# First stage of a fused attention kernel: PSUM operands for VectorE, feature halves added by TensorE, first head's loads moved into the stage

## The diff under test

In the first stage the mean and the variance are taken by two products each, added up in PSUM, where GpSimd used to add the two feature halves first. The reciprocal deviation is written to PSUM, and the normalisation reads it there. elu + 1 is formed as max(q + b + 1, exp(-relu(-(q + b)))), with its first operand read from PSUM; the rotated values are multiplied and added in place in PSUM, and are held there until their second part has been split off. hT has one buffer instead of two. The order of calls on every engine is new. The buffers of the attention's operands are made before the first stage; within it, after turns 2, 4 and 6, three quarters of head 0's K and both first Q chunks are loaded, and the attention stage loads only the last quarter. In the attention stage kf and kr have semaphores of their own, and at a change of head kf is loaded as soon as the denominators have been taken.

```diff
+    def load(self, sp, dst, f, of_k, row, col, n, done):
+        rows = self.parts[:, 2 * (2 * f + of_k):2 * (2 * f + of_k) + 2].rearrange("t m p n -> t (m p) n")
+        at = 0
+        for i, group in enumerate((3, 2, 1)):
+            if of_k:
+                src = rows[i:i + 1, ds(row, E), ds(col, n)].broadcast_to([group, E, n])
+            else:
+                src = rows[0:group, ds(row, E), ds(col, n)]
+            sp.dma_start(dst[at:at + group * E], src).then_inc(done, 16)
+            at += group * E
+
+    def load_q(self, sp, row, col, slot):
+        self.load(sp, self.qf[:, slot], 0, 0, row, col, CH, self.q_loaded[slot])
+        self.load(sp, self.qr[:, slot], 1, 0, row, col, CH, self.q_loaded[slot])
+
+    def load_kf(self, sp, row, p):
+        at = p * self.KCOLS
+        self.load(sp, self.kf[:, at:at + self.KCOLS], 0, 1, row, at, self.KCOLS, self.kf_loaded[p])
+
+    def load_kr(self, sp, row, p):
+        at = p * self.KCOLS
+        self.load(sp, self.kr[:, at:at + self.KCOLS], 1, 1, row, at, self.KCOLS, self.kr_loaded[p])
...
+            load_x(2)
             for i in range(NC):
-                load_x(i + 2)
+                load_x(i + 3)
                 store(i, 0, PLAIN)
...
+                if i >= 2 and i % 2 == 0:
+                    for n in range(NPART):
+                        for name in NAME:
+                            sp.wait_ge(s[f"stored{n + 1}_{name}"], 16 * i)
+                    head_buffers.load_kf(sp, 0, i // 2 - 1)
+                    head_buffers.load_kr(sp, 0, i // 2 - 1)
+                    if i <= 4:
+                        head_buffers.load_q(sp, 0, (i // 2 - 1) * CH, i // 2 - 1)
...
-            def sum_x(i):
-                if there(i):
-                    pool.wait_ge(s["xT_kept"], i + 1)
-                    if i:
-                        pool.wait_ge(s["mean_done"], i)
-                    nc.gpsimd.tensor_tensor(hsum[:], xT[:, 0, i * CH:(i + 1) * CH], xT[:, 1, i * CH:(i + 1) * CH], ALU.add).then_inc(s["hsum_ready"], 1)
...
             def turn(i):
-                part3(i - 1, PLAIN, 1)
-                sum_x(i + 1)
-                part3(i - 1, ROT, 0)
                 part3(i - 1, ROT, 1)
-                sum_squares(i + 1)
                 rest_plain(i, 0)
+                part3(i, ROT, 0)
                 rest_plain(i, 1)
                 part3(i, PLAIN, 0)
-
-            for i in range(-1, NC + 1):
+                part3(i, PLAIN, 1)
+
+            for i in range(-2, NC + 1):
...
             def mean(i):
                 if there(i):
-                    pe.wait_ge(s["hsum_ready"], i + 1)
+                    pe.wait_ge(s["xT_kept"], i + 1)
                     if i:
                         pe.wait_ge(s["cen_ready"], i)
-                    nc.tensor.matmul(ps_s[:, 0, :], c.mean_w[:], hsum[:], start=True, stop=True).then_inc(s["mean_done"], 1)
+                    for k in range(DH):
+                        mm = nc.tensor.matmul(ps_s[:, 0, :], c.mean_w[:], xT[:, k, i * CH:(i + 1) * CH], start=(k == 0), stop=(k == DH - 1))
+                    mm.then_inc(s["mean_done"], 1)
...
             def variance(i):
                 if there(i):
-                    pe.wait_ge(s["sqsum_ready"], i + 1)
+                    pe.wait_ge(s["sq_ready"], i + 1)
                     if i:
-                        pe.wait_ge(s["ln_done"], i)
+                        pe.wait_ge(s["h_ready"], i)
                     if i == 2:
-                        pe.wait_ge(s["mod_rest_kept"], 1)
-                    nc.tensor.matmul(ps_s[:, 1, :], c.mean_w[:], sqsum[:], start=True, stop=True).then_inc(s["var_done"], 1)
+                        pe.wait_ge(s["gate_step"], GATE_STEPS)
+                    for k in range(DH):
+                        mm = nc.tensor.matmul(ps_s[:, 1, :], c.mean_w[:], sq[:, k, :], start=(k == 0), stop=(k == DH - 1))
+                    mm.then_inc(s["var_done"], 1)
...
-                        pe.wait_ge(s["sin_done"], QK * i + m - 1)
-                    nc.tensor.matmul(ps_q[:, 2 + m % 2, :], swap[:], fg[:, i % 2, PLAIN, m, :], start=True, stop=True).then_inc(s["rot_psum"], 1)
+                        pe.wait_ge(s["rest_rot"], 2 * i + m // 2)
+                    nc.tensor.matmul(ps_q[:, 2 + m % 2, :], swap[:], fg[:, i % 2, m, :], start=True, stop=True).then_inc(s["rot_psum"], 1)
...
             def turn(i):
-                project(i, 0)
-                project(i, 1)
+                mean(i + 1)
+                project(i, 2)
+                swap_pairs(i, 0)
+                project(i, 3)
+                swap_pairs(i, 1)
+                project_v(i)
                 if i == 1:
-                    pe.wait_ge(s["wmod_rest_loaded"], 16)
-                    pe.wait_ge(s["ln_done"], 2)
+                    pe.wait_ge(s["wmod_rest_loaded"], 32)
+                    pe.wait_ge(s["h_ready"], 2)
                     modulate(range(2, 6), ps_s[:, 1, :]).then_inc(s["mod_rest_done"], 1)
-                turn_x(i + 1)
-                swap_pairs(i, 0)
-                project(i, 2)
-                mean(i + 1)
-                swap_pairs(i, 1)
-                project(i, 3)
+                variance(i + 1)
+                turn_x(i + 2)
                 swap_pairs(i, 2)
-                variance(i + 1)
                 swap_pairs(i, 3)
-                project_v(i)
+                project(i + 1, 0)
+                project(i + 1, 1)
...
             def deviation(i):
                 if there(i):
                     act.wait_ge(s["ln_done"], i + 1)
-                    if i:
-                        act.wait_ge(s["h_ready"], i)
-                    nc.scalar.activation(rstd[:], lnv[:], ACT.Exp, scale=-0.5).then_inc(s["rstd_ready"], 1)
-
-            def grow(i, m):
+                    nc.scalar.activation(ps_s[:, 1, :], lnv[:], ACT.Exp, scale=-0.5).then_inc(s["rstd_ready"], 1)
+
+            def low(i, m):
                 if there(i):
                     act.wait_ge(s["q_psum"], QK * i + m + 1)
                     if i or m >= 2:
                         act.wait_ge(s["plain_ready"], QK * i + m - 1)
-                    nc.scalar.activation(grown[:, m % 2, :], ps_q[:, m % 2, :], ACT.Exp, bias=c.bqkv[:, m:m + 1]).then_inc(s["grown_ready"], 1)
-
-            def positive(i, m):
-                if there(i):
-                    nc.scalar.activation(pos[:, m % 2, :], ps_q[:, m % 2, :], ACT.Relu, bias=c.bqkv[:, m:m + 1]).then_inc(s["pos_ready"], 1)
+                    nc.scalar.activation(grown[:, m % 2, :], ps_q[:, m % 2, :], ACT.Relu, bias=minus_b[:, m:m + 1], scale=-1.0)\
+                      .then_inc(s["low_ready"], 1)
+
+            def grow(i, m):
+                if there(i):
+                    act.wait_ge(s["low_ready"], QK * i + m + 1)
+                    nc.scalar.activation(grown[:, m % 2, :], grown[:, m % 2, :], ACT.Exp, scale=-1.0).then_inc(s["grown_ready"], 1)
...
-                    nc.scalar.activation(p1[:, kind, 2 * g:2 * g + 2], fg[:, i % 2, kind, 2 * g:2 * g + 2], ACT.Copy)\
+                    nc.scalar.activation(p1[:, kind, 2 * g:2 * g + 2], take(i, PLAIN, g) if kind == PLAIN else ps_q[:, 2:4], ACT.Copy)\
...
             def turn(i):
-                part1(i - 1, ROT, 1)
-                grow(i, 0)
-                positive(i, 0)
-                grow(i, 1)
-                keep_x(i + 1)
-                positive(i, 1)
-                part2(i - 1, ROT, 1)
-                grow(i, 2)
-                positive(i, 2)
+                low(i, 3)
+                grow(i, 3)
                 part1(i, PLAIN, 0)
-                square(i + 1)
-                grow(i, 3)
-                positive(i, 3)
                 part1(i, ROT, 0)
                 logarithm(i + 1)
+                deviation(i + 1)
                 part1(i, PLAIN, 1)
-                deviation(i + 1)
+                keep_x(i + 2)
+                part2(i, ROT, 0)
                 part2(i, PLAIN, 0)
-                part2(i, ROT, 0)
+                low(i + 1, 0)
+                grow(i + 1, 0)
+                part1(i, ROT, 1)
+                low(i + 1, 1)
+                grow(i + 1, 1)
+                low(i + 1, 2)
                 part2(i, PLAIN, 1)
+                grow(i + 1, 2)
+                square(i + 2)
+                part2(i, ROT, 1)
...
                     dve.wait_ge(s["rstd_ready"], i + 1)
                     dve.wait_ge(s["cen_ready"], i + 1)
-                    if i >= 2:
-                        dve.wait_ge(s["v_psum"], i - 1)
-                    nc.vector.tensor_tensor(hT[:, i % 2], cen[:], bcast(rstd[:], 1, DH), ALU.mult).then_inc(s["h_ready"], 1)
+                    if i:
+                        dve.wait_ge(s["v_psum"], i)
+                    nc.vector.tensor_tensor(hT[:], cen[:], bcast(ps_s[:, 1, :], 1, DH), ALU.mult).then_inc(s["h_ready"], 1)
 
             def combine(i, m):
                 if there(i):
                     dve.wait_ge(s["grown_ready"], QK * i + m + 1)
```

(162 more changed lines are left out.)

93 lines of the change are left out of this document (41 added, 52 removed).

## The computation

```python
def rotary(x):   # x1, x2: even and odd features; cos, sin by position
    r1 = x1 * cos - x2 * sin
    r2 = x1 * sin + x2 * cos

mod = silu(L0_c) @ L0_wmod                  # six vectors: sa, ca, ga, sb, cb, gb
h = layernorm(x) * (1 + ca) + sa            # x: 4096 x 256
q, k, v = split(h @ w_qkv + b_qkv)          # 16 heads of 16
q, k = elu(q) + 1, elu(k) + 1
weights = (rotary(q) @ rotary(k).T) / (q @ k.T)
x = x + ga * ((weights @ v) @ w_out + b_out)
# then two layers of windowed attention and MLP, not touched by the change
```

## Baseline

| what | value |
|---|---|
| time, median of 3 (range) | 4794.53 us (4793.36 to 4798.05) |
| the profiled execution: its time, its span | 4794.25 us, 4792.4 us |
| busy over the whole span | TensorE 4517.2, VectorE 3861.5, ScalarE 3424.6, GpSimd 3141.6 us |
| window 124 to 152 us (28 us of the first stage), busy | TensorE 23.70, VectorE 26.61, ScalarE 18.97, GpSimd 22.09 us; granted clock 0.89 |
| window 208 to 236 us (end of the first stage), busy | TensorE 14.26, VectorE 22.16, ScalarE 13.40, GpSimd 20.55 us; granted clock 0.81 |
| window 1200 to 2000 us (attention), busy | TensorE 797.45, VectorE 792.55, ScalarE 747.26, GpSimd 779.44 us; granted clock 1.00 |
| VectorE's waits from 60 to 200 us | 6.0 us for ScalarE's exponential, 1.0 us for TensorE's swapped pairs, 0.4 us others |

### Its profile

The page is one execution under the profiler, slowest core; times in us unless marked ns, Lnnn a source line. Parts: engine busy times, 40 slices in busy tenths (PEclk is TensorE's granted clock), DMA queues, the critical chain, the costliest instruction groups (busy, mean ns, idle before and its releaser), DMA issues. The chain is left out here.

```text
span 4792.4 us, 146584 instructions
## 1 busy us (share of the span) xinstructions
PE 4517.2 (94%) x49556; PEld 2228.4 (46%) x49556; DVE 3861.5 (81%) x5638; ACT 3424.6 (71%) x4607; POOL 3141.6 (66%) x2078
## 2 busy tenths in 40 slices
PE   7689999999999999999999998599998989999899
PEld 4334444444444444444444443267775436777543
DVE  6889999999999999999999997566664236666433
ACT  5589999999999999999999996255553225555422
POOL 5789999999999999999999996122221112222110
PEclk9899999999999999999999999899999999999999
DMA  4401001001100110100001001300000000000000
GB/s 143 161 28 30 22 21 30 28 16 30 28 22 24 29 28 16 29 28 19 26 28 30 16 27 58 136 4 4 4 4 18 0 24 4 4 4 4 0 13 22
DMA packets 136781, 139.09 MB, mean 29 GB/s; under 512 B 43352, under 2 KB 103936, under 8 KB 136704
## 3 DMA queue, kind: packets, MB, share of 16 engines
q1 hardware_dynamic: 136704, 138.27, 9.6%
HBM read 92.05 MB, written 46.14 MB: 29 GB/s over the span
## 5 line engine op out<-in xcount | busy, mean ns | idle before, releaser
L711 POOL TENSOR_TENSOR y<-y 128x1024 f32<-128x1024 f32 x1408 | 2620.1, 1894 | 76.6 <-ACT y L804 76.0
L840 DVE TENSOR_TENSOR wt<-ps_n,y 128x512 f32<-128x512 f32 x4096 | 2607.7, 685 | 53.3 <-PE ps_n L729 30.0
L804 ACT ACTIVATE y<-ps_d 128x1024 f32<-128x1024 f32 x2048 | 1990.7, 1031 | 192.8 <-PE ps_d L729 113.6
L729 PE MATMUL ps_n<-qr,kr 96*32 96x512 bf16 x16384 | 1435.1, 380 | 0.0
L729 PE MATMUL ps_d<-qf,kf 96*32 96x512 bf16 x16416 | 1253.4, 379 | 7.7 <-DMA kr<-qk_parts 6.0
L747 PE MATMUL ps_o<-wt,v_pair 128*32 128x512 f32 x8200 | 1068.8, 594 | 6.5 <-DVE wt L840 0.5
L729 PEld LDWEIGHTS ps_n<-qr,kr 96*32 96x32 bf16 x16384 | 443.5, 95 | 795.3 <-DVE wt L840 531.3
L729 PEld LDWEIGHTS ps_d<-qf,kf 96*32 96x32 bf16 x16416 | 445.3, 96 | 595.7 <-issue 229.6
L812 ACT ACTIVATE y<-y 128x1024 f32<-128x1024 f32 x640 | 681.4, 1065 | 0.0
L1326 ACT ACTIVATE wa_pr<-wa_sm,wa_mn 128x256 f32<-128x256 f32 x512 | 254.2, 497 | 323.6 <-DVE wa_mn L1409 323.6
L1153 POOL TENSOR_TENSOR wa_u<-wa_u,wa_vs 128x256 f32<-128x256 f32 x64 | 46.6, 729 | 659.5 <-DVE wa_vs L1377 659.5
(11 more groups left out here) (155 smaller groups left out, 4064.2 us busy)
## 6 DMA issues: line engine op xcount, KB each, us to landing
qk_parts<-p SPq DMA_DIRECT2D x48, 512.0 KB, 3.4
value_groups<-osb SPq DMA_DIRECT2D x512, 32.0 KB, 1.6
og<-value_groups SPq DMA_DIRECT2D x32, 512.0 KB, 7.2
qf<-qk_parts SPq DMA_DIRECT2D x128, 48.0 KB
qr<-qk_parts SPq DMA_DIRECT2D x128, 48.0 KB
kf<-qk_parts SPq DMA_DIRECT2D x64, 96.0 KB
kr<-qk_parts SPq DMA_DIRECT2D x64, 96.0 KB
xn<-in_L_attn_x SPq DMA_DIRECT2D x8, 512.0 KB, 4.8
```

The lines of the kernel that those rows point to most:

```text
L711: nc.gpsimd.tensor_tensor(y[:, r], y[:, r], y[:, r], ALU.mult).then_inc(sq_pool, 1)
L729: mm = nc.tensor.matmul(out[COLS * g:COLS * (g + 1)], stationary[:, at + COLS * g:at + COLS * (g + 1)], moving, start=True, stop=True)
L804: nc.scalar.activation(y[:, u % YRING], ps_d[:, u % 2], ACT.Abs_reciprocal_sqrt).then_inc(rsqrt_done, 1)
L840: nc.vector.tensor_tensor(wt[:, tile % WRING, :], ps_n[:, tile % NRING, :], y[:, u % YRING, tile % 2, :], ALU.mult).then_inc(w_ready, 1)
```

## Measured

Change in run time: -1.3%.

With the change the kernel takes 4734.68 us (median of 4 runs, 4731.23 to 4737.43); beside it the kernel before took 4796.29 us (4793.36 to 4800.69). The ratio is 0.987, with a 95% interval from 0.9853 to 0.9888: 61.6 us less by the medians. The forecast was 38 us less.

What follows compares the result with a forecast made beforehand. VectorE was taken to bound the first stage, with TensorE ending the turn after the change. 4794.5 - 25 (shorter turns) - 12 (earlier loads) = 4757 us, taken as 4756 us, 8 times in 10 between 4734 and 4776.

Steps and rivals of the forecast that it cites:

- what bounded the stage: First stage: VectorE sets the pace, at 25.1 us a turn, its operations summing to about 23.7 us of it.
- the first term: First stage: PSUM operands shorten VectorE's operations, TensorE then ends a turn at 22 us; 8 x 3.1 = 25 us saved.
- VectorE's relief: First stage: with a PSUM operand a turn of VectorE loses 5.5 us and comes to about 18 us.
- TensorE at 22 us a turn: First stage: two more f32 products, four records of about 0.67 us, on 21 us busy; TensorE ends the turn.
- the hand-over: Between first and attention stage: with only the last quarter of K to load, products begin right away; about 12 us saved.
- The feared block of SyncE's queue: First stage: 12 to 18 loads in a turn block SyncE's queue, helping stretch the turn to 28 us.
- the attention stage: Behind the first stage: bound by VectorE too, its work the same, so no change expected.
- The rival for slower: First stage: held banks and blocked SyncE queue stretch the turn to 28 us, costing 23 us: 4806 us; slower 0.04.

## Afterwards

### Why the time fell, and where the prediction missed

**The main cause.** The kernel fell from 4796.3 to 4734.7 us. The first stage became 41.8 us shorter (240.0 to 198.2 us), mostly because VectorE and GpSimd no longer hold each other up. Before, VectorE's operations with two SBUF operands ran up to two and a half times as long as bare when they started behind a GpSimd operation that reads SBUF: the normalisation 3.15 us against 1.23 us, the rotated addition on average 2.16 us against 1.22 us. Two runs show it from two sides. The changed kernel with VectorE's operands put back in SBUF lost 39.7 of those 41.8 us and took 4776.4 us. The kernel before, with GpSimd's subtractions cut to 8 of 512 columns and all operands left in SBUF, had the bare durations in the normalisation and the addition, and ended the stage at 191.8 us; part of that gain is GpSimd's own missing work. How much the new order of calls adds to the PSUM operands is open, as the old order with PSUM operands was not tried.

**Right: what bounded the stage, and the first term's mechanism.** The prediction said that VectorE set the pace of the first stage, at 25.1 us for a turn of 512 tokens, and that a PSUM operand would take the normalisation, the rotated addition and combine to 1.21, 1.21 and 0.68 us. They took 1.22, 1.23 and 0.75 us. The beat, the distance of two normalisations in the middle of the stage, fell from 24.7 to 18.4 us.

**Mis-sized, without effect on the time: VectorE's relief.** It was put at 5.5 us a turn, to about 18 us. Over four turns with the change VectorE was busy for 63.96 us, 16.0 us a turn; in four turns of before it was 93.1 us, 23.3 us a turn: 7.3 us less. What the sum left out is that operations which keep two SBUF operands can gain too: times-cos fell from 2.13 to 1.28 us without being changed, twice a turn. Its long duration was GpSimd's as well, since it took 1.23 us in the kernel before with the quiet GpSimd. Part of its gain came with the new order of calls: with VectorE's operands back in SBUF it took 1.62 us on average. GpSimd gained likewise: its subtractions to bf16 went from 3.0 to 2.15 us.

**The step that failed: TensorE at 22 us a turn.** The prediction took TensorE's busy time of before as 21 us a turn, added four records of 0.67 us for the two new f32 products, discounted the sum a little, and let TensorE end the turn at 22 us. TensorE was the right engine, but it took 18.2 us a turn, and the beat was 18.4 us. The sum was too large in three places. The 21 us came from a window of 28 us, which is no whole number of turns; over four whole turns of before TensorE was busy for 77.2 us, 19.3 us a turn. That busy time was in turn inflated by the waiting that the change removed: the granted clock was 0.91 over those turns, and with GpSimd quiet the same products in the same order took 17.1 us a turn at clock 1.00. And the two products cost 1.7 us a turn, not 2.7: with the change TensorE was busy for 79.2 of 80 us, 18.2 us a turn, and without them for 75.7 of 80 us, 16.5 us a turn. That TensorE did set the pace is shown: without the second product of mean and variance the kernel took 4719.6 us instead of 4734.7 us and the beat fell to 17.4 us. With the warm-up and the turn that computes the modulation, eight turns saved 41.8 us where 25 us were forecast; these 16.8 us are most of the 23.6 us by which the forecast saving was short.

**Right: the hand-over.** The prediction put the loads of head 0 that moved into the stage at about 12 us; the stretch from table load to first output copy fell by 13.5 us. Putting all of head 0's loads behind the stage again costs 9.7 us of kernel time and 8.8 us of that stretch. The remaining part was not tried alone. The feared block of SyncE's queue by loads inside the stage did not come: the stage ended at 198.2 us with them and at 198.4 us without.

**Missed: the attention stage.** No change was expected; it was 5.3 us shorter (2695.8 to 2690.5 us). TensorE's waits for kr loads at changes of head, 3.2 us before, are gone, which fits the separate semaphores and earlier loads of kf. But the kernel before with the quiet GpSimd, whose attention is unchanged, needed 2692.9 us, while the six kernels with the changed attention needed 2689.1 to 2691.2 us. This term was not tested by itself; by these spans it is worth between 2 and 7 us. The prediction also called this stage bound by VectorE; from 1200 to 2000 us of before VectorE was busy for 792.55 us and TensorE for 797.45 us, so the bound by VectorE is not shown.

**The half of the change that did not help.** The change is also that TensorE adds the feature halves instead of GpSimd. In the new order this is not where the time comes from: with GpSimd adding them again, and the sum for the mean placed right, the kernel took 4728.5 us against 4734.7 us, in ranges that touch, and the stage was 11.4 us shorter, since TensorE is now the engine without slack. Its worth is that it needs no place in GpSimd's list: with the sum three operations further back the kernel took 4767.8 us, and TensorE waited 19.4 us for it within 80 us.

**The rival for slower** was a turn of 28 us through PSUM banks that are held until VectorE and ScalarE are done with them. The turn took 18.4 us. VectorE and ScalarE had room (69.3 and 66.9 us busy of 80), and TensorE waited for the freed banks for 0.8 us in four turns.

### What to carry to other kernels

Where two engines share a way into SBUF, a long mean duration may be a neighbour's time: compare it with the same operation when the neighbour is idle (here the first turn), and expect other operations that read both operands from SBUF to gain, the untouched ones and the neighbour's too. To forecast the next bound, do not add to an engine's busy time as measured while it starved, and measure it over whole turns; for TensorE, count the products at full clock and back to back (here 18 us, not 22). A result that other engines wait for costs what stands ahead of it in its engine's list: moving one line was worth 39 us.

### What the runs showed of the hardware

Two things were not expected. VectorE and GpSimd slow each other in turn, and the blocked time shows as busy time of both: GpSimd's subtraction of 128 x 1024 f32 took 2.96 us beside VectorE and 2.13 us in the changed kernel, VectorE's 3.15 us beside GpSimd and 1.22 us without. The Trainium skill (SBUF — State Buffer, Who interferes with whom) says that issue order and not the shape of the operation decides who blocks; the kernel before agrees, as there a subtraction of two SBUF operands took 1.22 us when it started 0.25 us ahead of GpSimd's, and the normalisation of the same size, behind it, 3.15 us. And the part behind the attention stage, the same code in all builds, took 1832.3 us in the kernel before and 1838.5 us in the kernel with GpSimd's sum for the mean three operations late in its list; its cause is open, and differences of a few us between two kernels' totals can come from there.
